# Two 64-token attention layers and three feeds written as one list of tile steps

### What is the reference?

```python
x = x + _L0_attn_a_ref(_layernorm(x), ...)
x = x + _L0_ffn_ref(_layernorm(x), ...)      # the block of the change
x = x + _L0_attn_b_ref(_layernorm(x), ...)
x = x + _L0_ffn_ref(_layernorm(x), ...)      # the same block again
x = x + _L1_attn_a_ref(_layernorm(x), ...)
# then the routed ffn, the gated scan and the routed ffn once more

def _layer(x, wqkv, qs, ksc, wo, lg, lb, w1, b1, w2, b2):
    h = shift_token(x)                 # features 64..127 come from the token before
    q, k, v = split(h @ wqkv)          # 8 heads of 64
    q, k = rotary_xpos(l2norm(q) * qs, l2norm(k) * ksc)
    x = x + local_attention(q, k, v) @ wo   # 64-token windows, each with the window before it
    h = layernorm(shift_token(x)) * lg + lb
    a, g = split(h @ w1 + b1)
    return x + (a * gelu(g)) @ w2 + b2

for l in range(2):                     # _L0_ffn_ref
    x = _layer(x, ...)
```

### Which lines change?

The two layers and their feeds become one stage with one list per engine over tiles 0 to 7 (tile `u` is tile `u % 4` of layer `u // 4`). The feed ahead of layer 0, the one between the layers and the plain feed behind layer 1 become the steps x_stats, x_root, x_norm, x_turn and refeed, one tile at a time, placed in the lists (numbers 0 to 3, 4 to 7 and 8 to 11). Refeed, the copy out of PSUM, runs on ScalarE; the second feed is transposed straight out of `hs`, without the copy into `xn`; the first feed's result is written to `hs` directly. `u`, `gelu`, the normalized tile and the gated unit's transposed input get double buffers of their own, so the waits on `raw` and on `feedT` go away. Where layer 1 reuses PSUM banks or `v`, `vb` and `kT` of layer 0, waits are added for tile 4. The steps of layer 1 no longer stand in the order of layer 0, and the table that ScalarE needs for Ln and Exp is loaded again behind gelu 3.

```diff
         WINDOW_ORDER = {
+            "tensor": "x_turn 0, project 0, project_v 0, x_turn 1, x_turn 2, x_turn 3, project 1, project 2, turn_over 0, project_v 1, compare 0, project 3, "
+                "turn_over 1, project_v 2, compare 1, turn_over 2, turn_p 0, project_v 3, mix 0, turn_p 1, out 0, turn_over 3, mix 1, compare 2, out 1, shift "
+                "0, compare 3, turn_h 0, shift 1, gates 0, turn_p 2, turn_h 1, mix 2, gates 1, out 2, turn_p 3, shift 2, down 0, mix 3, turn_h 2, x_turn 4, "
+                "gates 2, out 3, down 1, shift 3, down 2, x_turn 5, project 4, turn_h 3, x_turn 6, gates 3, project 5, project_v 4, project 6, down 3, "
+                "turn_over 4, x_turn 7, project_v 5, compare 4, turn_over 5, project 7, project_v 6, compare 5, turn_over 6, turn_p 4, project_v 7, turn_p 5, "
+                "mix 4, mix 5, out 4, out 5, compare 6, turn_over 7, shift 4, shift 5, compare 7, turn_h 4, turn_h 5, gates 4, turn_p 6, gates 5, turn_p 7, "
+                "mix 6, mix 7, out 6, out 7, shift 6, shift 7, down 4, down 5, turn_h 6, turn_h 7, gates 6, gates 7, x_turn 8, down 6, x_turn 9, down 7, "
+                "x_turn 10, x_turn 11",
+            "scalar": "zero_column 0, refeed 0, raw 0, refeed 1, refeed 2, root 0, refeed 3, raw 1, values 0, keep_k 0, raw 2, root 1, values 1, root 2, raw 3, "
+                "keep_k 1, exp 0, values 2, keep_k 2, exp 1, keep_high 0, root 3, values 3, keep_o 0, keep_high 1, keep_k 3, keep_o 1, exp 2, keep_high 2, "
+                "exp 3, keep_o 2, gelu 0, gelu 1, keep_high 3, keep_o 3, refeed 4, gelu 2, refeed 5, raw 4, refeed 6, gelu 3, tables 0, root 4, raw 5, values "
+                "4, root 5, keep_k 4, raw 6, values 5, refeed 7, root 6, keep_k 5, exp 4, raw 7, values 6, exp 5, keep_high 4, keep_k 6, values 7, keep_high "
+                "5, root 7, keep_o 4, keep_o 5, keep_k 7, exp 6, exp 7, keep_high 6, gelu 4, keep_high 7, gelu 5, keep_o 6, keep_o 7, gelu 6, gelu 7, refeed "
+                "8, refeed 9, refeed 10, refeed 11",
+            "vector": "x_stats 0, x_stats 1, x_norm 0, x_stats 2, x_stats 3, x_norm 1, x_norm 2, x_norm 3, square_sum 0, parts 0, q_turn 0, norm 0, square_sum 1, "
+                "parts 1, keep_q 0, q_turn 1, square_sum 2, norm 1, parts 2, keep_q 1, max 0, q_turn 2, parts 3, norm 2, scale 0, max 1, keep_q 2, keep_low "
+                "0, square_sum 3, q_turn 3, scale 1, norm 3, add 0, keep_low 1, keep_q 3, max 2, add 1, moments 0, h_norm 0, affine 0, scale 2, moments 1, "
+                "max 3, h_norm 1, keep_low 2, affine 1, scale 3, add 2, glu 0, keep_low 3, moments 2, glu 1, h_norm 2, h_add 0, affine 2, add 3, glu 2, "
+                "moments 3, h_add 1, h_add 2, h_norm 3, affine 3, square_sum 4, parts 4, glu 3, q_turn 4, norm 4, parts 5, h_add 3, square_sum 5, q_turn 5, "
+                "keep_q 4, norm 5, square_sum 6, max 4, keep_q 5, parts 6, q_turn 6, norm 6, max 5, scale 4, parts 7, scale 5, q_turn 7, keep_low 4, "
+                "square_sum 7, keep_low 5, keep_q 6, norm 7, add 4, add 5, max 6, keep_q 7, moments 4, moments 5, h_norm 4, h_norm 5, affine 4, max 7, scale "
+                "6, affine 5, scale 7, keep_low 6, keep_low 7, glu 4, glu 5, add 6, add 7, moments 6, moments 7, h_add 4, h_norm 6, h_norm 7, affine 6, "
+                "x_stats 8, affine 7, h_add 5, x_stats 9, x_norm 8, glu 6, x_norm 9, glu 7, h_add 6, x_stats 10, h_add 7, x_stats 11, x_norm 10, x_norm 11",
+            "pool": "x_root 0, x_root 1, x_root 2, x_root 3, clear 0, k_parts 0, k_parts 1, k_parts 2, k_parts 3, h_root 0, h_root 1, h_root 2, h_root 3, k_parts "
+                "4, k_parts 5, k_parts 6, k_parts 7, h_root 4, h_root 5, h_root 6, h_root 7, x_root 8, x_root 9, x_root 10, x_root 11"}
         KEYS = 2 * WINDOW
...
+                     ("v", TILES * 512), ("vb", TILES * 512), ("p", 2 * 1024), ("pT", 2 * 1024), ("oT", 2 * 512),
+                     ("u", 2 * 384), ("gelu", 2 * 384), ("hn", 2 * 128), ("fT", 2 * 128), ("xn", 2 * 128)])
...
-        u_of = lambda b: wcv(0, "raw")[:, 384 * b:384 * b + 384]
-        g_of = lambda b: wcv(0, "raw")[:, 768 + 384 * b:768 + 384 * b + 384]
-        normed_of = lambda b: wcv(0, "raw")[:, 1536 + 128 * b:1536 + 128 * b + 128]
+        u_of = lambda b: two("u", b, 384)
+        g_of = lambda b: two("gelu", b, 384)
+        normed_of = lambda b: two("hn", b, 128)
+        fT_of = lambda b: two("fT", b, 128)
+        xn_of = lambda b: two("xn", b, 128)
+        x_bank = lambda u: bank(0, 4 + 2 * (u % 2) + u % TILES // 2)[:, 0:T]
...
-                    for name in ("q_parts", "k_parts", "squared"):
-
-                        done(name, TILES - 1)
+                def h_norm(u, b, done):
+                    done("h_root", u)
+                    done("h_turned", u - 2)
+                    j = u % TILES
...
+                def affine(u, b, done):
+                    done("h_turned", u)
+                    done("gated", u - 2)
+                    l = u // TILES
+                    eng.tensor_scalar(fT_of(b), values_bank(b)[:, 128:256], lgb[:, l, 0:1], lgb[:, l, 1:2], ALU.mult, ALU.add)\
...
+                x_steps = [0]
+
+                def x_step(ins):
+                    ins.then_inc(signals["x_steps"], 1)
+                    x_steps[0] += 1
+
+                def x_stats(u, b, done):
+
+                    j = u % TILES
+                    if u >= LAST_FEED:
+                        done("h_added", u - TILES)
+                        x_step(eng.tensor_tensor(x[:, j, :], x[:, j, :], hs[:, j, :], ALU.add))
+                        done("x_steps", x_steps[0] - 1)
+                    x_step(eng.bn_stats(stat(0, XSTATS + 6 * b, 6), x[:, j, :]))
+                    done("x_steps", x_steps[0] - 1)
+                    x_step(eng.bn_aggr(stat(0, XMEAN + 2 * j, 2), stat(0, XSTATS + 6 * b, 6)))
+                    done("x_steps", x_steps[0] - 1)
+                    x_step(eng.tensor_scalar(stat(0, XVAR + j), stat(0, XMEAN + 2 * j + 1), LN_EPS, None, ALU.add))
+
+                def x_norm(u, b, done):
+                    j = u % TILES
+                    done("x_root", feed_place(u))
+                    if u >= LAST_FEED:
+                        done("x_turned", u - 2 if u >= LAST_FEED + 2 else -1)
+                    eng.tensor_scalar(xn_of(b) if u >= LAST_FEED else hs[:, j, :], x[:, j, :], stat(0, XMEAN + 2 * j), stat(0, XVAR + j), ALU.subtract, ALU.mult)\
+                        .then_inc(signals["x_normed"], 1)
                 self.in_order(eng, base, WINDOW_ORDER["vector"], {
-                    "moments": moments, "h_norm": h_norm, "affine": affine, "glu": glu, "h_add": h_add,
+                    "x_stats": x_stats, "x_norm": x_norm, "moments": moments, "h_norm": h_norm, "affine": affine, "glu": glu, "h_add": h_add,
                     "parts": parts, "square_sum": square_sum, "q_turn": q_turn, "norm": norm, "keep_q": keep_q, "max": maximum, "scale": scale,
...
+                def tables(u, b, done):
+                    eng.preload_act_table_set("natural_log_exp_and_others")
+
+                def zero_column(u, b, done):
+                    eng.activation(feedT[64:128, 0, 0:1], zero[64:128, :], ACT.Copy)
+
+                def refeed(u, b, done):
+                    at = T * (u % TILES)
+                    done("x_turned", u)
+                    if u >= LAST_FEED:
+                        eng.activation(feedT[:, 0, at:at + T], x_bank(u), ACT.Copy).then_inc(slot_free, 1)
+                    else:
+                        n = min(T, N - at - 1)
+                        eng.activation(feedT[0:64, 0, at:at + T], x_bank(u)[0:64, :], ACT.Copy)
+                        eng.activation(feedT[64:128, 0, at + 1:at + 1 + n], x_bank(u)[64:128, 0:n], ACT.Copy).then_inc(signals["refed"], 1)
+                tables(0, 0, None)
                 self.in_order(eng, base, WINDOW_ORDER["scalar"], {
...
+                def x_root(u, b, done):
+                    j = u % TILES
+                    done("x_steps", x_steps_of(u) - 1)
+                    eng.tensor_tensor(stat(0, XVAR + j), stat(0, XVAR + j), minus_half[:, 0:1], ALU.pow).then_inc(signals["x_root"], 1)
...
+                    w = lambda n: wqkv[:, l, 512 * n:512 * n + 512]
                     tokens = feedT[:, 0, T * j:T * j + T]
-                    done("q_raw", j - 1)
+                    done("refed", u)
+                    done("q_raw", u - 1)
+                    if u == TILES:
+                        done("glued", TILES - 2)
                     eng.matmul(bank(0, 0), tokens, w(0), start=True, stop=True).then_inc(signals["projected"], 1)
-                    done("k_raw", j - 1)
+                    done("k_raw", u - 1)
+                    if u == TILES:
+                        done("h_added", TILES - 2)
                     eng.matmul(bank(0, 1), tokens, w(1), start=True, stop=True).then_inc(signals["k_projected"], 1)
 
...
+                def project_v(u, b, done):
```

(100 more changed lines are left out.)

260 lines of the change are left out of this document (123 added, 137 removed), and 3 rows, old and new, of the table WINDOW_ORDER.

### Where does the old version spend its time?

One profiled execution on the slowest core, in us unless ns is written; L12 is line 12 of the kernel. 1 busy time (PEld: TensorE's weight loads), 2 busy tenths in 40 slices (PEclk: granted clock), 3 DMA queues, 4 the chain that ended last, 5 costly groups with the idle time before them and its releaser, 6 DMA issues. The chain is left out here.

```text
span 724.8 us, 19882 instructions; the slowest of 8 cores (717.6 to 724.8 us)
## 1 busy us (share of the span) xinstructions
PE 484.3 (67%) x8188; PEld 356.9 (49%) x8188; DVE 529.8 (73%) x1506; ACT 317.4 (44%) x872; POOL 185.2 (26%) x259
## 2 busy tenths in 40 slices
PE   3798557776777466787667758994545658985144
PEld 1595225652567132466246634663234558984014
DVE  4987699858975439975798665785875684496886
ACT  2533346625754005752575336774142554322114
POOL 4902432016400117301540010001100525252110
PEclk9999788996899658899789976998666775555566
DMA  6018000000000000000000000000000000000000
GB/s 185 2 26 266 13 1 1 1 1 0 1 2 1 0 0 1 0 2 1 0 2 2 1 0 1 2 2 1 1 0 1 0 2 2 0 0 0 0 0 14
DMA packets 4686, 9.80 MB, mean 14 GB/s; under 512 B 786, under 2 KB 2580, under 8 KB 4500
## 3 DMA queue, kind: packets, MB, share of 16 engines
q1 hardware_dynamic: 4628, 9.04, 4.3%
HBM read 8.78 MB, written 0.26 MB: 12 GB/s over the span
## 5 line engine op out<-in xcount | busy, mean ns | idle before, releaser
L1880 PE MATMUL P<-turnt,wqkv 32*32 32x17 f32 x3840 | 58.1, 209 | 4.5 <-issue 4.5
L1880 PEld LDWEIGHTS P<-turnt,wqkv 32*32 32x32 f32 x3840 | 57.1, 149 | 4.8 <-issue 4.8
L237 POOL TENSOR_TENSOR small<-small,minus_half 128x4 f32<-128x4 f32 x11 | 11.2, 1014 | 152.3 <-DVE small L1001 144.1
L803 ACT ACTIVATE arena<-P,small 128x128 f32<-128x128 f32 x128 | 44.9, 380 | 5.4 <-DVE small L699 5.2
L1863 PE MATMUL P<-feedT,gwa 128*128 128x128 f32 x136 | 25.7, 376 | 16.5 <-DVE arena L1718 15.9
L1105 PE MATMUL P<-masks,arena 128*128 128x128 f32 x40 | 10.1, 402 | 39.4 <-DVE arena L1007 19.3
L854 POOL TENSOR_TENSOR small<-small,minus_half 128x1 f32<-128x1 f32 x16 | 9.0, 562 | 106.9 <-DVE small L724 106.9
L1316 ACT ACTIVATE arena<-P,small 128x128 f32<-128x128 f32 (+3 forms) x64 | 30.1, 524 | 13.4 <-DVE small L1243 13.1
L668 DVE TENSOR_REDUCE small<-arena 128x16 f32<-128x1024 f32 x16 | 19.4, 1211 | 22.3 <-ACT arena L776 22.3
L1734 DVE STREAM_TRANSPOSE wqkv<-arena 128x512 f32<-128x512 f32 x30 | 20.7, 701 | 19.8 <-PE P L1880 17.3
L769 ACT ACTIVATE arena<-P 128x512 f32<-128x512 f32 x16 | 9.4, 586 | 56.2 <-PE P L862 56.2
(11 more groups left out here) (342 smaller groups left out, 1520.2 us busy)
## 6 DMA issues: line engine op xcount, KB each, us to landing
wqkv<-in_L_ffn_wqkv SPq DMA_DIRECT2D x1, 1536.0 KB, 6.7
gwa<-in_gates_a SPq DMA_DIRECT2D x1, 1088.0 KB, 13.3
turnt<-in_rope SPq DMA_DIRECT2D x2, 512.0 KB, 9.9
w<-in_L_ffn_w SPq DMA_DIRECT2D x1, 682.0 KB, 9.1
fw<-in_routed_w SPq DMA_DIRECT2D x2, 320.0 KB
bf_tables<-in_bf_tables SPq DMA_DIRECT2D x1, 544.0 KB, 8.1
wwo<-in_window_wo SPq DMA_DIRECT2D x1, 512.0 KB, 7.5
masks<-in_masks SPq DMA_DIRECT2D x1, 384.0 KB, 4.1
```

The source lines that it names most:

```text
L803: ins = eng.activation(two("p", b, 1024)[:, KEYS * h:KEYS * h + KEYS], bank(0, 4 + 2 * b + h // 4)[:, KEYS * (h % 4):KEYS * (h % 4) + KEYS ...
L1880: ins = eng.matmul(bank_[rows, b], ring_gates[rows, k, TILE_BLOCKS * a + b], ring_factor[rows, k, TILE_BLOCKS * a + b], start=False, stop= ...
```

### How fast was the old version?

| what | before |
|---|---|
| device time, median of 3 runs | 727.86 us (726.78 to 728.68) |
| the profiled execution, its own time | 726.87 us |
| its span, slowest core (all eight 717.6 to 724.8) | 724.8 us |
| PE busy in the span | 484.3 us (67%) |
| DVE busy | 529.8 us (73%) |
| ACT busy | 317.4 us (44%) |
| POOL busy | 185.2 us (26%) |

### What was predicted before the run?

VectorE was taken to bound the layers, a chain through all engines the seams. 727.9 us less 21.2 (10.6 a block) plus 3 given back is 709.7; a denser layer 1 made it 708, range 699 to 718.

### What happened to the run time?

Run time went down by 4.5%.

The changed kernel takes 695.55 us (694.85 to 696.89, 4 runs) against 728.27 us for the kernel before (4 runs): ratio 0.9554, 95% interval 0.953 to 0.9577. It is 32.7 us faster. I had said 708 us, range 699 to 718.

A forecast was written before the change was run, and what follows sets the result against it.

The forecast's parts named there:

- the new order of layer 1: Inside layer 1: a denser order of its steps may add a little, taking the forecast from 709.7 to 708 us.
- The middle seam: Between layers 0 and 1: tile 4's projection starts 4.9 us sooner, on a warmer TensorE; 5.9 us saved a block.
- The front: Feed ahead of layer 0: tile 0 alone passes in about 3.8 us instead of 6.1; 2.3 us saved a block.
- The plain feed behind layer 1: After the last addition: single tiles leave only the last tile's chain, 3 us instead of 5.4; 2.4 saved a block.
- give-back: ScalarE's copies, late last gelu and table load, and VectorE's small single-tile statistics: 1.5 us lost a block.
- The way named for a slower kernel: All engines stall where a strict list is wrong: 1.4 us on each of 16 layer tiles, 732 us; slower 0.05.
- the gated unit's own buffers: In the gated unit: little expected from giving it buffers of its own; no size given.

### Why was the prediction wrong?

The direction was right and the size was not: 20 us were forecast, 32.7 us came. The main cause of the outcome is that the seams, the passages between a feed and a layer or between two layers, overlap. With the seams fused and every step inside the layers left in its old order the kernel took 700.05 us against 726.43, that is 26.4 us (22 to 33 by the interval of the ratio), where the forecast had 18.2: 21.2 us of gain less 3 given back. Most of the rest is the new order of layer 1, which brought 6.5 us where 1.7 were forecast. More than half of the seams' gain is the middle one, between the layers: in that same kernel layer 0 up to layer 1's first reduce is 14.6 us shorter over the two blocks. With that overlap alone undone the changed kernel took 709.86 us, 14.3 us more.

- The middle seam was priced at 5.9 us a block, from 4.9 us of an earlier start and 1 us of a warmer TensorE. The mechanism was right. The traces show 7.0 and 6.7 us; the two first projections fell from 2.07 and 1.91 us at a granted clock of 0.59 to 1.03 and 1.02 us at 1.00, so the clock was worth 1.9 us and not 1, and the earlier start 5.1.
- The front, the feed ahead of layer 0, was priced at 2.3 us a block, by letting tile 0 alone pass it in 3.8 us. Tile 0 passed in 3.0 and the front brought 3.2 us (11.77 to 8.59 and 11.79 to 8.55).
- The plain feed behind layer 1 was priced at 2.4 us a block. It brought 2.65 and 2.41 us, as said.
- Together the seams had 21.2 us in the sum and gave 26.4 us in the run that has them alone.
- A step that failed in kind is the give-back of 1.5 us a block, for ScalarE's longer list, the last gelu behind tile 4's copies, the table load among work, and small statistics by single tiles on VectorE. ScalarE's timeline of the changed kernel shows the first three where I had put them, and that they were free:

```profile
155.19 1.06 ACT L826 ACTIVATE arena<-arena 128x1024 f32<-128x1024 f32 x1
...
156.77 0.88 ACT L877 ACTIVATE arena<-P,window_columns 128x128 f32<-128x128 f32 x3
157.66 1.28 ACT L880 ACT_TABLE_LOAD   x1
158.96 0.22 ACT L843 ACTIVATE small<-small 128x16 f32<-128x16 f32 x1
159.21 0.22 ACT L845 ACTIVATE small<-small 128x16 f32<-128x16 f32 x1
```

  The root is done at 159.43 us and VectorE, which has the rotary products meanwhile, reads it at 161.67, with no idle time between 156.28 and there. I had charged VectorE for another engine's work. It is the place that makes the load free: in the kernel with the old lists, where it stands ahead of tile 4's copy, the copy started 0.7 us late. The small statistics did cost work, some 2.5 us of VectorE's busy time in a front against 1.6, but the fronts came out 3.2 us shorter with that in them.
- The largest single miss is the order of the steps inside the layers, which was given 1.7 us ("a denser order of layer 1 may add a little"). Layer 1's new list brings 6.5 us: with the seams fused, the old list in both layers took 700.05 us and the new list in layer 1 alone 693.5. It does so without removing a wait. In the unfused kernel the same 115 VectorE instructions of one layer fell from 57.21 to 54.70 us of busy time and idle time stayed at 10 us, and the trace points to GpSimd: a product that takes 0.41 us alone took 1.48 us where it was issued beside a GpSimd instruction, and of the time by which that layer's instructions exceed the shortest of their kind, 10.6 us before and 8.0 after, all but 0.5 us lies beside GpSimd. I read VectorE's busy time before as fixed work. It was not.
- Layer 0's new list brings nothing that shows, though VectorE's busy time in the whole kernel falls by another 5.3 us with it (517.7 to 512.4): busy time saved is not time saved where a wait takes its place. Without the overlap it costs: both new lists in the unfused kernel made it 0.57% slower (730.99 against 726.76 us), with layer 0 12 us longer and layer 1 8 us shorter over the two blocks. The way named for a slower kernel, strict lists that stall every engine, is real there; in the changed kernel, with the overlap, layer 0 takes 140.36 us over the two blocks against 143.18 with its old list, and layer 1 behind it 131.90 against 129.94.
- That the gated unit's own buffers bring little was right as said (ratio 0.9989 with them alone), but they are what lets tile 4 be projected into `raw` while tile 3's gated unit lives.

The parts can be added up in the kernel with the seams alone, by its trace and the one before: the two fronts are 6.4 us shorter, layer 0 with the middle seam 14.6, layer 1 0.6 and the two plain feeds 4.8, together 26.4, with 0.6 us more in the rest of the kernel. For the whole change the same reading gives 6.4, 16.8, 5.4 and 5.1, together 33.6, with 2.2 us more in the rest and a span 31.3 us shorter. The rest, which the change does not touch, differs by up to 5 us between the cores of one run, so sums of this kind hold to some 2 us.

Three things stay open. The changed kernel (695.55 us) stands 2 us over the one with layer 0's old list (693.5), but the two were not timed side by side and the intervals of their ratios overlap. That layer 1's list gains by meeting GpSimd less was read from durations; no run moved or removed GpSimd's steps alone. And the feeds' copies moved from VectorE to ScalarE together with the fusion; no run fused the seams with the copies left on VectorE, so how much of the 26.4 us hangs on the other engine is not shown.

### What carries over to other kernels?

Where stages of a few tiles follow each other, price a seam as the time from the last input that the next stage's first tile needs to that stage's first work on the bounding engine, and add what a lower clock does to the first matmuls there. Do not charge the sum for work on an engine that the bounding one never waits for. Before taking the busy time of an engine as fixed, compare equal instructions in its timeline: where their durations differ by a factor, the order of the list is worth time even though no wait shows it; and a few small steps of the next feed ahead of the chain that ends a stage can cost as much as a list gains (7.4 us here, between two runs on different chips).

### What did the runs show of the hardware that I had not expected?

- TensorE ran two 128x512 projections in 2.07 us where it had been busy for only 0.63 of the 3.1 us ahead of them (granted clock 0.59 over the 8 us of the feed and the projections) and in 1.03 us where gated-unit matmuls ran up to them (granted clock 1.00). That is a ratio of 2.0. The Trainium skill, "TensorE: Matmul & The Clock Gate", section "Part 1: The HAM clock gate (the "warmup" mystery)", has the array throttled by default, at half of 2.4 GHz, and activity releasing it; the trace agrees.
- A VectorE product of two SBUF operands, 128x256, took 0.41 us alone and 1.48 us when issued during a GpSimd addition of 1.41 us, and the same instruction repeated this in sixteen executions, nine alone and seven beside GpSimd. Reordering alone took 2.5 us of such time off a layer of 67 us.
